# Attention scores of two heads at a time, each over its own 32 rows of TensorE, in place of one head at a time over masked queries

### What does this kernel compute?

```python
# per image: N = 256 tokens, C = 256 channels, H = 8 heads, D = 32
q, k, v = (to_heads(t) for t in split(normed @ W_qkv.T, 3))
gate = sigmoid(to_heads(x @ W_gate.T + b_gate))
scores = einsum('bhid,bhjd->bhij', q, k) * D ** (-0.5)
attn = softmax(scores, axis=-1)
out = einsum('bhij,bhid->bhjd', attn, v) * gate
return x + out @ W_final.T + b_final
```

### Which lines change?

The masked copies of the query, their buffer, their semaphore and the mask are gone. TensorE reads 32 rows of the query and the same 32 rows of the keys. Two heads are done together, alternating between bank 6 and bank 7, at the four steps 3, 6, 9 and 12; a pair waits until all exponentials of the pair before are made. The maxima and exponentials of both heads follow one step later. The buffer of the masked copies also served for splitting weights in the set-up; a part of the buffer of the exponentials does that now.

```diff
-            QM, K = sb(one, "q_masked", HEADS, LOC), sb(one, "k", CH, LOC)
+            K = sb(one, "k", CH, LOC)
...
-            split_slots = [QM[:, 4 * i:4 * i + 4, :].rearrange("p (s c) n -> p s c n", s=2).bitcast(F32R) for i in range(2)]
+            split_slots = [EX[:, RAW_SLOTS + 2 * i:RAW_SLOTS + 2 * i + 2, :, :].bitcast(F32R) for i in range(2)]
...
-            SCORE_SLOTS = (3, 4, 5, 6, 7, 9, 10, 12)
+            SCORE_SLOTS = (3, 6, 9, 12)
...
-                def attn_scores(a, h):
-                    if h == 0:
+                def attn_scores(a, pair):
+                    m = 2 * pair // HPC
+                    if pair == 0:
+                        wait(pe, aq_taken, at(a, CH, CH))
                         wait(pe, ak_taken, at(a, CH, CH))
-                    elif h == 1:
                         wait(pe, av_taken, at(a, 1, 1))
                     else:
-                        wait(pe, as_exped, at(a, HEADS * LH, (h - 1) * LH))
-                    wait(pe, qm_ready, at(a, HEADS, h + 1))
+                        wait(pe, as_exped, at(a, HEADS * LH, 2 * pair * LH))
                     for i in range(LH):
-                        last = mm(halved(6 + h % 2)[:, i, :], QM[:, h, i * P:(i + 1) * P], K[:, h // HPC, :],
-                                  start=True, stop=True)
-                    last.then_inc(as_made, 1)
+                        for j in range(2):
+                            rows = slice((2 * pair + j) % HPC * D, ((2 * pair + j) % HPC + 1) * D)
+                            ins = mm(halved(6 + j)[:, i, :], AQ[rows, m, i * P:(i + 1) * P], K[rows, m, :],
+                                     start=True, stop=True)
+                            if i == LH - 1:
+                                ins.then_inc(as_made, 1)
...
-                            if p - 1 in SCORE_SLOTS: exp_attn(a, SCORE_SLOTS.index(p - 1))
+                            if p - 1 in SCORE_SLOTS:
+                                for j in range(2):
+                                    exp_attn(a, 2 * SCORE_SLOTS.index(p - 1) + j)
...
-                        if B and p - 1 in SCORE_SLOTS: max_attn(a, SCORE_SLOTS.index(p - 1))
+                        if B and p - 1 in SCORE_SLOTS:
+                            for j in range(2):
+                                max_attn(a, 2 * SCORE_SLOTS.index(p - 1) + j)
...
-                def mask_q(a):
-
-                    wait(pool, aq_taken, at(a, CH, CH))
-                    wait(pool, as_made, at(a, HEADS, 0))
-                    for h in range(HEADS):
-                        pool.tensor_tensor(QM[:, h, :], AQ[:, h // HPC, :], headmask[:, h % HPC:h % HPC + 1].to_broadcast([P, LOC]),
-                                           ALU.mult).then_inc(qm_ready, 1)
-
...
-                    if B: mask_q(a)
```

More of the change, by code:

```diff
@@ L144, in build @@
         n_ready, n_turned, n_taken = sem("n_ready"), sem("n_turned"), sem("n_taken")
-        aq_made, aq_taken, qm_ready = sem("aq_made"), sem("aq_taken"), sem("q_masked_ready")
+        aq_made, aq_taken = sem("aq_made"), sem("aq_taken")
         ak_made, ak_taken = sem("ak_made"), sem("ak_taken")
@@ L185, in build @@
             pixmask = sb(one, "pixel_token_mask", SH)
-            headmask = sb(one, "head_mask", HPC)
             vcol = sb(one, "vectors_cols", len(VECS), CH)
@@ L359, in _ @@
                 sp.wait_ge(split_stored[1], 16 * 9)
-            SETUP_LOADS = 16 * (16 + 4 + len(VECS) + 1 + 2 * CH)
+            SETUP_LOADS = 16 * (15 + 4 + len(VECS) + 1 + 2 * CH)
             @block.tensor
@@ L707, in _ @@
                     (row_w, vecs[KVW, :].partition_broadcast(P)), (row_b, vecs[KVB, :].partition_broadcast(P)),
-                    (pixmask[:, :], masks_in[:, 0:SH]), (headmask[:, :], masks_in[:, SH:SH + HPC]),
+                    (pixmask[:, :], masks_in[:, 0:SH]),
                     (pb_raw, vecs[PB, :].partition_broadcast(P)), (bf_row[:, :], vecs[BFINAL, :].partition_broadcast(P)),
```

### What does the profiler show before the change?

One profiled execution on the slowest core, in us unless ns is written; L12 is line 12 of the kernel. 1 busy time (PEld: TensorE's weight loads), 2 busy tenths in 40 slices (PEclk: granted clock), 3 DMA queues, 4 the chain that ended last, 5 costly groups with the idle time before them and its releaser, 6 DMA issues. The chain is left out here.

```text
span 3127.5 us, 60530 instructions
## 1 busy us (share of the span) xinstructions
PE 2890.1 (92%) x19420; PEld 2650.0 (85%) x19420; DVE 2233.0 (71%) x5450; ACT 1432.5 (46%) x3197; POOL 1297.7 (41%) x1954
## 2 busy tenths in 40 slices
PE   3799999999999999999999999999999995999980
PEld 2799999999999999999999999999999994878770
DVE  4467777777777777777777777777777764777775
ACT  0244444444444444444444444444444442656554
POOL 2433333333333333333333333333333332466665
PEclk8699999999999999999999999999999997999995
DMA  5442222222222222222222222222222301777768
GB/s 189 142 144 83 81 81 81 81 81 81 81 81 81 81 81 81 81 81 81 81 81 81 81 81 81 81 81 81 81 81 81 123 8 56 258 269 265 268 205 330
DMA packets 122693, 354.63 MB, mean 113 GB/s; under 512 B 20256, under 2 KB 59680, under 8 KB 118304
## 3 DMA queue, kind: packets, MB, share of 16 engines
q1 hardware_dynamic: 94032, 308.07, 28.3%
q0 software_dynamic: 13248, 36.72, 3.1%
q10 hardware_dynamic: 15344, 9.00, 1.0%
HBM read 298.66 MB, written 110.76 MB: 131 GB/s over the span
## 5 line engine op out<-in xcount | busy, mean ns | idle before, releaser
L485 PE MATMUL bank<-score_weights_or_pooled,x_image 128*128 128x64 f32 x4096 | 511.9, 269 | 0.0
L485 PEld LDWEIGHTS bank<-score_weights_or_pooled,x_image 128*128 128x128 f32 x4096 | 497.0, 192 | 0.0
L704 ACT ACTIVATE score_weights_or_pooled<-bank 128x512 f32<-128x512 f32 x448 | 356.1, 827 | 304.4 <-PE bank L515 298.0
L515 PEld LDWEIGHTS bank<-attn_spread,x_turned 128*128 128x128 f32 x4096 | 477.5, 196 | 2.3
L515 PE MATMUL bank<-attn_spread,x_turned 128*128 128x64 f32 x4096 | 479.3, 278 | 0.0
L1010 DVE BATCH_NORM_STATS2 bn_pixels<-x_turned 128x6 f32<-128x256 f32 x1024 | 373.0, 413 | 95.7 <-ACT x_turned L704 84.8
L704 ACT ACTIVATE x_turned<-bank 128x512 f32<-128x512 f32 x512 | 302.2, 597 | 244.3 <-PE bank L474 243.6
L817 ACT ACTIVATE attn_exp<-bank,minus_max 128x256 f32<-128x256 f32 x512 | 238.7, 474 | 193.0 <-DVE minus_max L1074 193.0
L474 PE MATMUL bank<-ident,x_image 128*128 128x128 f32 x2048 | 311.1, 275 | 1.3 <-DVE score_weights_or_pooled L1004 1.3
L904 DVE TENSOR_REDUCE feats<-x_image 128x64 f32<-128x1024 f32 x256 | 303.7, 1208 | 5.8 <-DMA x_image<-in_x 5.8
L592 PE MATMUL bank<-k,q_masked 128*128 128x256 f32 x1024 | 278.5, 394 | 3.4 <-ACT attn_exp L817 3.3
(11 more groups left out here) (266 smaller groups left out, 5683.9 us busy)
## 6 DMA issues: line engine op xcount, KB each, us to landing
x_image<-in_x SPq DMA_DIRECT2D x128, 1024.0 KB, 5.1
layer_weights<-expert_weights_split SPq DMA_DIRECT2D x111, 512.0 KB, 6.1
rows_by_expert<-spare_rows SPq DMA_DIRECT2D x206, 264.0 KB, 5.1
rows<-rows_by_expert SPq DMA_DIRECT2D x37, 528.0 KB, 6.7
sums<-expert_sums SPq DMA_DIRECT2D x8, 2048.0 KB, 23.3
expert_weights_split<-q_masked SPq DMA_DIRECT2D x18, 512.0 KB, 3.1
out_dram<-sums ACTq DMA_DIRECT2D x8, 1024.0 KB, 5.8
bias<-in_eb SPq DMA_DIRECT2D x37, 128.0 KB, 4.5
```

What stands on the lines that cost most here:

```text
L485: last = mm(banks[2 + q % 2][:, (g % GPQ) * SH:(g % GPQ + 1) * SH], pixels(c, g), G[:, c, g * LPG:(g + 1) * LPG, :], start=(c == 0), stop= ...
L515: last = mm(banks[i % 2][:, (g % GPQ) * SH:(g % GPQ + 1) * SH], XT[:, g, c * P:(c + 1) * P], A[:, g, :, :], start=True, stop=True)
L704: return act.activation(out, in_, ACT.Copy)
```

### What were the times without the change?

| | |
|---|---|
| measured time | 3132.13 us |
| profiled execution: own time / span | 3129.82 us / 3127.5 us |
| TensorE matmul, weight load | 2890.1 us (92%), 2650.0 us (85%) |
| VectorE | 2233.0 us (71%) |
| ScalarE | 1432.5 us (46%) |
| GpSimd | 1297.7 us (41%) |
| one stretch inside one pass, 1507 to 1537 us | TensorE busy 30.00, VectorE 28.49, ScalarE 15.85, GpSimd 16.52 us |
| granted clock of TensorE in that stretch | 1.00 |

### Faster or slower?

The kernel now needs 1.9% more time.

The changed kernel takes 3196.39 us (median of 4 runs, 3172.24 to 3203.52) against 3132.85 us for the kernel before in the same comparison: ratio 1.0189, 95% interval 1.0135 to 1.0243, so slower by about 1.9%. Its runs spread over 1%, those of the kernel before over 0.07%.

The account below looks back on a forecast made before the run. TensorE, 92% busy, was taken to bound the loop. Cheaper score pairs (3 us an image), less waits, plus VectorE's relief left 0.6 to 1.1 us an image, 20 to 35 us over 31 images: 3106 us, range 3080 to 3137.

Parts of the forecast that it names:

- The worst case: Narrow matmuls don't overlap, each switch drains, a pair costs 2.1 us, same waits: about 3145 us; slower by over 0.2%: 0.16.
- the estimate: Score steps on TensorE: two heads side by side on different 32 rows take about 1.1 us a pair, against 1.84 us.
- Steps of the loop: TensorE's step behind the last scores starts near 1528.6 instead of 1529.68 us, 1.1 us an image less.
- Waits: TensorE waits about 0.6 us before the third pair and 1.8 us before the fourth, with VectorE running late.
- Attention output: TensorE waits 0.5 us before the attention output, which takes back part of the gain.
- Net: An image gets 0.6 to 1.1 us shorter with the later wait counted, 20 to 35 us over 31 images.
- Masked copies: Removing them from GpSimd speeds VectorE's tiny expert-choice operations (0.47 to 0.15 us), giving 2 us back before the first pair.

### Why was the prediction wrong?

The forecast was 3106 us, a gain of 20 to 35 us; measured were 3196.39 us, a loss of 63.5 us.

**Main cause.** The changed kernel loses TensorE's clock in 29 of the 31 images of its loop: behind an idle wait of 0.96 us ahead of the fourth pair of heads the granted clock goes from 1.00 to 0.50 (2.4 to 1.2 GHz) for about 3.4 or 10.2 us, 434 us at half clock in the span against 202 us before. The fall comes 1.4 to 2.4 us after the wait has ended. With that wait filled by four matmuls that compute nothing of use, and all else the same, the clock stayed up and the kernel took 3125.09 us: 71.3 us less than the changed kernel and 7 us less than the kernel before in that comparison (3131.96 us). So the lost clock is more than the whole slowdown.

**The step that failed.** The prediction saw the wait and booked it at its length ("TensorE waiting about 0.6 us before the third pair, 1.8 us before the fourth"). It has no term for the clock, which was 1.00 at this place in the kernel before. What was missing was the price of what the wait and the matmuls over 32 rows do together to the clock. Neither does it alone in this order: score matmuls over all 128 rows in the same pairs (the separation of heads left out) with a wait of 1.03 us in the same place left the clock up (3170.99 us, against 3145.18 us without the wait), and narrow pairs without the wait left it up (3125.09 us). Nor is the narrow form harmless without idle time: one head at a time over 32 rows, in eight steps, pulled the clock down in 24 of 31 images with no gap recorded and took 3586.84 us. What exactly is counted stays open: filling the wait with matmuls of 32 rows held the clock as well as filling it with full ones (3125.05 us), so the filled share of the array alone doesn't explain it. In the changed kernel itself 29 waits of 0.96 or 0.97 us were followed by a fall, one of 0.49 and one of 0.89 us were not; whether their length decided that, no run shows.

**The worst case had the wrong mechanism.** It was 3145 us, with two heads that don't run side by side. They do: a pair took 1.06 us, a single head in the same narrow form 1.05 us, and the estimate had been 1.1 us. Its sum doesn't come out either: four pairs at 2.1 us in place of 1.84 us are 1.04 us an image, 32 us over 31 images, so about 3164 us before any wait.

**The rest of the sum, at full clock.** This is read from the run with the wait filled.
- Steps of the loop: the stretch from an image's first transposes of pixels to the transposes behind its last scores was to shrink by 1.1 us; it went from 27.32 to 26.04 us, 1.28 us less.
- Waits: none of note ahead of the third pair (0.6 forecast), 0.96 us ahead of the fourth (1.8 forecast). VectorE is late there, as forecast: it starts on the third pair's maxima 2.7 us after the scores are made.
- Attention output: 6.90 us before, 7.69 us with the wait filled, so 0.79 us are given back where 0.5 were forecast, since TensorE comes sooner to scaled values that VectorE makes no sooner.
- Net: with the wait filled, 78.13 to 77.76 us an image, 0.37 us, where 0.6 to 1.1 were forecast, so over 31 images 11 us; 7 us are left in the time.
- Masked copies: VectorE's operation of the expert choice fell from 0.47 to 0.17 us with the copies gone from GpSimd, and that whole part from 4.8 us (1504.4 to 1509.2) to 2.4 us (1554.8 to 1557.2); 2 us were forecast. The Trainium skill ("SBUF — State Buffer", "SBUF: two separate sides") describes a port pair that VectorE and GpSimd take in turns as an exclusive lock; the 0.47 us during the copies and the 0.17 us without them agree. More than half of it did not last: right behind that part VectorE stood idle for 1.31 us, waiting for the next pixels. The pairs over 128 rows without masked copies took 78.36 us an image, 0.23 us more than the kernel before; what the copies' removal alone is worth was not measured.
- One slip: the prediction put an image at 93 us. It is 78.13 us. No term used it.

The run with the same pairs over 128 rows, beside the one with the wait filled, shows where the rest of the narrow form's gain went. The four pairs take 7.20 us an image there and 4.25 us in the narrow form, 2.95 us less, and 0.60 us arrive (78.36 against 77.76 us). 0.98 us go to the fourth pair, which starts 1.97 us behind the start of the matmuls ahead of the filling in place of 0.99 us; 0.72 us to the attention output (7.69 against 6.97 us); about 0.4 us to entering and leaving the narrow form; and 0.23 us to the transposes of the scores ahead of the fourth pair.

### What carries over to other kernels?

Before a change makes a saturated TensorE both wait and work on fewer rows, put a price on its clock, not only on the wait: here 0.96 us of idle time beside narrow matmuls made an image up to 4.1 us longer than with that time filled. Look at the granted clock in windows around each new wait, and if it falls, move work into the wait; even useless matmuls gave 71 us back. Narrow matmuls pay only side by side: one 32-row head alone took 1.05 us, longer than the 0.92 us of the masked one over 128 rows.

### What was unexpected about the hardware?

- Each of 29 idle times of 0.96 or 0.97 us among narrow pairs was followed by a fall of the granted clock from 1.00 to 0.50, which lasted 3.4 or 10.2 us with TensorE fully busy; 1.03 us among 128-row matmuls did nothing to it. Neither did 0.49 and 0.89 us among narrow pairs, once each.
- TensorE recorded as busy without a gap lost its clock behind three to seven single heads over 32 rows, in 24 of 31 images: 0.870 on average over the span.
- The loss isn't the same from image to image or from run to run: 78.55 or 81.84 us an image, and 3172 to 3203 us for one and the same kernel, where kernels that kept their clock stayed within 7 us.
- Entering the narrow form costs about 0.1 us that is recorded as busy: the third pair started 0.94 us behind the start of the eight matmuls ahead of it (1570.39 to 1571.33 us), the same pair over 128 rows 0.84 us behind. The Trainium skill ("TensorEngine Tiling (Array Packing)", "Key Properties") says that a change of tiling mode drains TensorE; 0.1 us on entering and about 0.05 us on leaving are seen here.
